# Flamingo layer on eight cores: order of the last pairs, weight units moved behind the output projection, and quantisation steps subtracted by TensorE

**Profiler page.** How to read it: one execution, slowest core, us unless ns; L and a number is a source line. 1 busy time by engine, 2 the same in 40 slices (tenths; PEclk the granted TensorE clock), 3 DMA queues, 4 the chain that set the end, 5 groups by cost and what they waited for, 6 DMA issues and landing times.

```text
span 174.6 us, 3390 instructions; the slowest of 8 cores (167.9 to 174.6 us)
## 1 busy us (share of the span) xinstructions
PE 134.9 (77%) x1010; PEld 97.8 (56%) x1012; DVE 126.4 (72%) x239; ACT 85.9 (49%) x137; POOL 61.3 (35%) x86
## 2 busy tenths in 40 slices
PE   3899599997399989596957997479993779638662
PEld 3788497864256858274843866436541635217252
DVE  2998676999936369379996999705018972999974
ACT  3042355455742696556983588834721524742110
POOL 3622611856052088304444043430000028524510
PEclk9999969999955799789996999957999969996999
DMA  5799795948986889993000000000000800000003
GB/s 125 188 230 319 199 248 155 179 138 248 241 201 195 159 238 294 288 282 125 0 4 2 0 4 0 2 0 4 0 0 13 358 25 0 2 0 0 2 0 120
DMA packets 9498, 20.02 MB, mean 115 GB/s; under 512 B 1518, under 2 KB 5000, under 8 KB 9289
## 3 DMA queue, kind: packets, MB, share of 16 engines
q1 hardware_dynamic: 6649, 11.16, 23.7%
q0 software_dynamic: 1584, 5.77, 12.0%
q10 hardware_dynamic: 1248, 2.89, 5.7%
HBM read 17.70 MB, written 2.11 MB: 113 GB/s over the span
## 4 chain that ended last, share of the span: by engine, by line
PE 48%; issue 17%; DVE 14%; DMA 8%; ACT 5%; POOL 3%; SPq 2%; DVEq 1%; ACTq 0%; POOLq 0%
DMA wq_sb<-in_wq 8%; PE ps L1175 7%; PE ps L1283 5%; PE ps L1392 5%; PE ps L1311 4%; PE ps L1251 4%; PE ps L1206 4%; PE ps L1176 3%; PE ps L1265 3%; PE ps L1191 3%; PE ps L1267 3%; ACT w_step L632 3%; PE ps L1306 2%; PE ps L1290 1%; DVE gu_rows L837 1%
## 5 line engine op out<-in xcount | busy, mean ns | idle before, releaser
L521 POOL TENSOR_SCALAR w_step<-w_step 128x1024 bf16<-128x1024 bf16 (+1 forms) x15 | 18.0, 1199 | 39.1 <-ACT w_step L632 38.8
L960 DVE TENSOR_REDUCE negmax<-ps 128x4 bf16<-128x1024 f32 x16 | 19.5, 1219 | 9.5 <-PE ps L1251 9.2
L1176 PE MATMUL ps<-minus_bf,w_step 128*128 128x128 bf16 x132 | 25.7, 230 | 0.0
L714 ACT ACTIVATE pT<-ps 128x1024 f32<-128x1024 f32 x16 | 16.3, 1021 | 10.4 <-PE ps L1267 10.4
L1185 PE MATMUL ps<-ident 128*128 128x128 f32 x92 | 14.8, 330 | 8.4 <-DVE pT L1085 2.8
L1175 PE MATMUL ps<-ident,gu_rows 128*128 128x128 f32 x88 | 18.8, 306 | 2.7 <-DVE gu_rows L837 1.5
L1185 PEld LDWEIGHTS ps<-ident 128*128 128x128 f32 x92 | 14.0, 241 | 9.3 <-issue 9.3
L1283 PE MATMUL ps<-pT,v_aug 128*17 128x256 f32 x128 | 10.7, 461 | 10.8 <-ACT token_cols L726 8.0
L837 DVE SCALAR_TENSOR_TENSOR gu_rows<-gu_rows,w_factor,w_step 128x512 f32<-128x512 f32 x22 | 17.5, 807 | 1.4 <-POOL w_step L521 1.4
L1265 PE MATMUL ps<-q_stack,k_stack 96*128 96x256 bf16 x64 | 17.7, 305 | 0.0
L1267 PE MATMUL ps<-ident_bf,negmax 128*128 128x128 bf16 x128 | 17.5, 237 | 0.0
(11 more groups left out here) (150 smaller groups left out, 275.6 us busy)
## 6 DMA issues: line engine op xcount, KB each, us to landing
d_rows<-in_w_down ACTq DMA_DIRECT2D x2, 704.0 KB, 9.8
rope_space<-in_w_down SPq DMA_DIRECT2D x2, 704.0 KB, 7.0
wq_sb<-in_wq SPq DMA_DIRECT2D x2, 512.0 KB, 12.2
wout_sb<-in_wout ACTq DMA_DIRECT2D x1, 1024.0 KB
k_scratch<-tail_space SPq DMA_DIRECT2D x6, 128.0 KB, 4.7
q_scratch<-tail_space SPq DMA_DIRECT2D x6, 128.0 KB, 2.9
k_stack<-k_scratch SPq DMA_DIRECT2D x6, 128.0 KB
q_stack<-q_scratch SPq DMA_DIRECT2D x6, 128.0 KB, 5.1
```

The source lines that it names most:

```text
L521: nc.gpsimd.tensor_scalar(step, step, STEP_CEILING, STEP_FLOOR, ALU.min, ALU.max).then_inc(w_floored_pool, 1)
L960: nc.vector.tensor_reduce(negmax[:, s % 2].rearrange("p g t -> p (g t)"), ps[:, S_BANK:S_BANK + 2].rearrange("p h (t n) -> p (h t) n", n=N ...
L1176: mm = nc.tensor.matmul(turned, step[:, src], minus_bf[:], start=False, stop=True)
```

**Timings so far.**

| what | value |
|---|---|
| time before, median of 3 (lowest, highest) | 174.81 us (173.44, 175.1) |
| the profiled execution's own time | 176.31 us |
| its span on the slowest core (core 2), granted clock 0.902 | 174.6 us |
| spans of the eight cores | 167.9 to 174.6 us |
| busy: TensorE, VectorE, ScalarE, GpSimd | 77%, 72%, 49%, 35% |
| chain that ended last, by engine | PE 48%, issue 17%, DVE 14%, DMA 8%, ACT 5%, POOL 3% |
| chain: starts of two successive weight blocks (L1175) at full clock | 121.25 and 121.43 us |
| last output projection ends, by the chain | 132.17 us |
| first product of the FFN (L1392) starts | 140.96 us |

**Task.**

```python
x = x + tanh(g_xattn[0]) * xattn(layernorm(x), ctx, pos, pos, Wq, Wkv, Wout, bout)
x = x + tanh(g_ffn[0]) * ffn(layernorm(x), w_gate, w_up, w_down, up_idx, down_idx)
...
# xattn: 32 heads of 16; q and k rotated by axial rope; softmax(q k^T / 4) v; then @ Wout + bout
# ffn (512 -> 1408 -> 512):
def _reorder_quantize_x(x, idx):
    scale = max(abs(x)) / (448 * 6)
    xr = (x / scale)[:, idx]
    scale_x = max(abs(xr), axis=1) / 448
    return fp8_e4m3(xr / scale_x), scale_x, scale
def _qlinear(qx, scale_x, scale, W, idx):
    Wr = W[:, idx]
    w_scale = max(abs(Wr), axis=1) / 448
    return qx * scale_x @ (fp8_e4m3(Wr / w_scale) * w_scale).T * scale
g = _qlinear(*quantised_x, w_gate); u = _qlinear(*quantised_x, w_up)
y = _qlinear(*quantised(silu(g) * u), w_down)
```

**Change tried.** In the loop, ScalarE copies a finished group of attention output ahead of its copies of weight pieces and its Abs passes. The exponents and the exponential of the last pair come at the end of slot 15, where before they had a slot 16. The last two w_down units are turned behind the whole output projection, and the 14 warming matmuls there are gone. The steps of h and t are bfloat16, scaled by 2^20 in the Abs pass; TensorE subtracts them while it transposes float32, so the separate subtractions of VectorE and GpSimd are gone. Transposes of t go in three pieces of up to 512 columns, where there were two of 5 and 6 blocks. In the tail VectorE takes tile 0 ahead of tile 1 and alternates tile 1's gate scaling with tile 0's maxima; ScalarE copies both tiles of hT ahead of any silu, and copies all pieces of tT.

```diff
-WARMING, WARMING_Q, WARMING_H, WARMING_T, WARMING_TURN = 12, 8, 14, 9, 3
-T_PIECES = [(0, 5), (5, IK - 5)]
+WARMING, WARMING_Q, WARMING_T = 12, 8, 9
+T_PIECES = [(lo // P, cols // P) for lo, cols in CHUNKS]
...
# ScalarE
-            for s in range(PAIRS + LAG):
+            for s in range(PAIRS):
...
-                copies(s)
-                steps(s)
                 k = quad_at(s, A_COPY)
                 if k is not None and k % 2:
                     copy_group(k // 2)
+                copies(s)
+                if s == PAIRS - LAG:
+                    exponentials(PAIRS - LAG)
+                steps(s)
                 k = quad_at(s, O_COPY)
                 if k is not None:
                     copy_values(k)
...
+            copies(PAIRS)
+            u = UNIT_OF["d", DK - 1]
+            copy_turned(u, 0)
+            abs_h(0)
+            copy_turned(u, 1)
+            abs_h(1)
+            copy_turned(u, 2)
             roots(1)
-            abs_h(0)
-            abs_h(1)
...
             for t in range(QT):
                 copy_h(t)
+            for t in range(QT):
                 silu(t)
-            for t in range(QT):
                 abs_t(t)
-            copy_t(0, 0)
-            copy_t(0, 1)
-            copy_t(1, 0)
+            copy_t(0)
+            copy_t(1)
...
# VectorE, h
+            add_attention(0)
+            statistics(0, 0)
+            add_attention(1)
+            statistics(0, 1)
+            statistics(1, 0)
+            centre(0)
+            maximum_h(0)
+            statistics(1, 1)
+            invert_h(0)
+            centre(1)
+            scale_h(0)
+            floor_h(0)
+            maximum_h(1)
+            sum_h(0)
+            invert_h(1)
+            roots(2)
+            scale_h(1)
+            floor_h(1)
             sum_h(1)
+            for step in range(3, LN_STEPS):
+                roots(step)
...
# VectorE, t
-            scale_gate(0)
-            scale_gate(1)
+            for n in range(len(CHUNKS)):
+                scale_gate(0, n)
             multiply_up(0, 0)
             multiply_up(0, 1)
             chunk_maximum(0, 0)
             multiply_up(0, 2)
+            scale_gate(1, 0)
             chunk_maximum(0, 1)
+            scale_gate(1, 1)
             chunk_maximum(0, 2)
+            scale_gate(1, 2)
+            maximum_t(0)
             multiply_up(1, 0)
...
-            cols = PIECE_COLS[1]
-            dve.wait_ge(t_summed[1], QT)
-            nc.vector.tensor_tensor(t_q[QT - 1][:, cols], t_sb[QT - 1][:, cols], t_step[QT - 1][:, cols], ALU.subtract).then_inc(t_quant[QT - 1][1], 1)
...
# TensorE
                 weights(s)
+                if s == PAIRS - LAG:
+                    exponents(PAIRS - LAG)
                 k = quad_at(s, VALUES)
                 if k is not None:
                     values(k)
             last = QUADS - 1
+            turn_values(last - 1)
             project_bias(1)
+            project_out(0, DK - 2)
+            project_out(1, 0)
             values(last)
-            weights(PAIRS + LAG)
-            project_out(1, 0)
+            project_out(1, 1)
+            pe.wait_ge(scales_set, 1)
+            nc.tensor.transpose(ps[0:SCALE_COLS, SCALES_BANK, 0:P], w_scale[:], ident[:]).then_inc(scales_turned, 1)
             turn_values(last)
-            project_out(1, 1)
+            project_out(1, DK - 2)
             turn_group(DK - 1)
-            project_out(1, DK - 2)
             project_out(0, DK - 1)
             project_out(1, DK - 1)
-            weights(PAIRS + LAG + 1)
+            weights(PAIRS)
+            weights(PAIRS + 1)
...
                 for k in range(DK):
-                    mm = nc.tensor.transpose(ps[:, H_BANKS[t]].bitcast(BF16)[:, k * P:(k + 1) * P], h_q[:, t, k * P:(k + 1) * P], ident_bf[:])
+                    turned, cols = ps[:, H_BANKS[t], k * P:(k + 1) * P], slice(k * P, (k + 1) * P)
+                    nc.tensor.matmul(turned, h[:, t, cols], ident[:], start=True, stop=False, is_transpose=True)
+                    mm = nc.tensor.matmul(turned, h_step[:, t, cols], minus_bf[:], start=False, stop=True)
...
             turn_t(0, 0)
+            turn_t(0, 1)
             down(0, 0)
-            turn_t(0, 1)
+            turn_t(0, 2)
             down(0, 1)
             turn_t(1, 0)
+            down(0, 2)
             turn_t(1, 1)
-            warm(WARMING_TURN, RESULT_BANKS[-1])
-            for n in range(1, len(RESULTS)):
-                down(n, 0)
-                down(n, 1)
+            down(1, 0)
+            down(2, 0)
+            turn_t(1, 2)
+            for piece in range(1, len(T_PIECES)):
+                down(1, piece)
+                down(2, piece)
```

More of the change, by code:

```diff
@@ L319, in flamingo_layer @@
         h_floored, h_summed, h_turned, h_copied = (sem("h_" + n) for n in ("floored", "summed", "turned", "copied"))
-        h_quant = [sem(f"h_quant{t}") for t in range(QT)]
         g_full, g_scaled, silu_done, silu_scaled = sem("g_full"), sem("g_scaled"), sem("silu_done"), sem("silu_scaled")
         u_full, t_set, t_max, t_inverted, t_scaled = (sem(n) for n in ("u_full", "t_set", "t_max", "t_inverted", "t_scaled"))
[L323 to L326, removed]
+        t_part_max, t_abs, t_floored, t_summed, t_turned, t_copied = (sem("t_" + n) for n in ("part_max", "abs", "floored", "summed", "turned", "copied"))
         y_full, y_scaled, y_added, stored = sem("y_full"), sem("y_scaled"), sem("y_added"), sem("stored")
@@ L782, in abs_t, with copy_t @@
                     act.wait_ge(t_set, t * len(CHUNKS) + n + 1)
[L783 to L793, removed]
+                    nc.scalar.activation(t_step[t][:, lo:lo + cols], t_sb[t][:, lo:lo + cols], ACT.Abs, scale=STEP_SHIFT).then_inc(t_abs, 1)
+            def copy_t(t):
+                for n, (lo, cols) in enumerate(CHUNKS):
+                    piece = t * len(CHUNKS) + n
+                    act.wait_ge(t_turned, piece + 1)
+                    nc.scalar.copy(tT[t][:, lo:lo + cols], ps[:, TT_BANKS[piece % 2], 0:cols]).then_inc(t_copied, 1)
+            copies(PAIRS)
[5 more added lines that the diff above has]
+            copy_turned(u, 2)
             roots(1)
-            abs_h(0)
-            abs_h(1)
             nc.scalar.activation(unused[:, 4:5], gates[:, 0:1], ACT.Silu)
@@ L840, in weights @@
             def weights(s):
+                if s == SCALES_AT:
+                    dve.wait_ge(w_max, len(UNITS))
+                    nc.vector.tensor_scalar(w_scale[:], w_amax[:], 1.0 / FP8_MAX, None, ALU.mult).then_inc(scales_set, 1)
                 for u in at(MAX_AT, s):
@@ L980, in _, with add_attention @@
                 weights(s)
-            dve.wait_ge(gate_set, 1)
-            for t in range(QT):
+            def add_attention(t):
                 dve.wait_ge(out_full, t + 1)
@@ L988, in _, with statistics, centre, maximum_h @@
                                                op0=ALU.mult, op1=ALU.add).then_inc(x2_set, 1)
[L989 to L995, removed]
+            def statistics(t, step):
+                dve.wait_ge(x2_set, t + 1)
+                layer_norm(dve, 1, t, step, x_sb)
+            def centre(t):
+                dve.wait_ge(ln_done[1][t], 2)
                 nc.vector.tensor_scalar(h[:, t], x_sb[:, t], mv[:, 1, t, 0:1], None, ALU.subtract).then_inc(h_set, 1)
-            for t in range(QT):
+            def maximum_h(t):
                 dve.wait_ge(h_set, t + 1)
                 nc.vector.tensor_reduce(h_amax[:, t, 0:1], h[:, t], AX.X, ALU.max, apply_absolute_value=True).then_inc(h_max, 1)
-            for t in range(QT):
+            def invert_h(t):
                 dve.wait_ge(h_max, t + 1)
                 nc.vector.reciprocal(h_amax[:, t, 1:2], h_amax[:, t, 0:1]).then_inc(h_inverted, 1)
-            for t in range(QT):
+            def scale_h(t):
                 dve.wait_ge(h_inverted, t + 1)
-                nc.vector.tensor_scalar(h_amax[:, t, 3:4], h_amax[:, t, 1:2], FP8_MAX * STEP_SHIFT, None, ALU.mult).then_inc(h_scaled, 1)
                 nc.vector.tensor_scalar(h_amax[:, t, 2:3], h_amax[:, t, 1:2], FP8_MAX, None, ALU.mult).then_inc(h_scaled, 1)
@@ L1040, in _, with scale_gate @@
             nc.vector.tensor_scalar(gates[:, 1:2], gates[:, 1:2], 1.0 / FP8_MAX, None, ALU.mult).then_inc(gate_scaled, 1)
[L1042 to L1048, removed]
+            def scale_gate(t, n):
+                lo, cols = CHUNKS[n]
+                dve.wait_ge(scales_in["gate"], 16)
+                dve.wait_ge(g_full, t * len(CHUNKS) + n + 1)
+                nc.vector.tensor_tensor(gate_sb[t][:, lo:lo + cols], ps_g[:, lo:lo + cols], gate_scale[:, lo:lo + cols],
+                                        ALU.mult).then_inc(g_scaled, 1)
             def chunk_maximum(t, n):
@@ L1079, in scale_t, with floor_t, sum_t @@
                                         ALU.mult, ALU.mult).then_inc(t_scaled, 1)
[L1081 to L1092, removed]
+            def floor_t(t):
```

(74 more changed lines are left out.)

82 lines of the change are left out of this document (26 added, 56 removed).

**Predicted.** TensorE's program order was taken to bound the kernel up to the end of the output projection (132.17 us), VectorE behind it. Gains of 6 + 1.2 + 2.5 sum to 9.7 us, from 174.8 to 165.3 us, range 162 to 169.5 us.

**After the run.** New time over old: 0.968, so faster.

The changed kernel takes 172.44 us (median of 20 runs, 167.56 to 174.51), the kernel before 175.91 us (median of 20, 173.44 to 180.89). The ratio of the times is 0.968, 95% interval 0.963 to 0.973, which is 5.6 us of 175.91.

A forecast was written before the change was run, and what follows sets the result against it.

The forecast's parts named there:

- The attention stretch: Up to the end of the output projection: 9.8 us leave, a new wait of some 2.4 us comes; net gain 6 us.
- one wait of 3.46 us: Attention stretch: TensorE idles 3.46 us for a copy behind ScalarE's Abs pass; the copy now comes first.
- the slow clock behind it: After that idle time the clock is 0.53 for 5.7 us, costing about 2.5 us against full speed.
- The weight blocks: 22 blocks of the last two w_down units, 3.8 us of an almost full TensorE, move under VectorE's LayerNorm.
- The new wait: Quad 6's values copied behind the last Abs pass of 1.47 us: some 2.4 us, perhaps a slow clock again.
- The h stage: Subtraction of 0.68 us and tile 1's work ahead of tile 0's transposes go; float32 transposes take 0.3 more; gain 1.2 us.
- The tail: Last subtraction and part of the flooring go, last copy becomes three blocks; gain 2.5 us, as smaller pieces cost extra instructions.
- The wait of silu behind the copy of tile 1's h: Tail: tile 0's first multiplication starts sooner, but silu waits and the same work fills VectorE; counted as nothing.
- VectorE's 2.10 us subtraction: Tail: the last subtraction, 2.10 us, goes; part of the 2.5 us gain.
- The strongest way to the other side: TensorE, unwarmed and idling, runs output projection and all products at half clock: 176 us; slower by over 1% had chance 0.02.

**Why the prediction was right in direction and wrong in size.**

The changed kernel took 172.44 us; 165.3 us had been forecast, with 169.5 us as the upper end. The main cause of the measured gain is one move on ScalarE: the copy of a finished attention group now stands ahead of the copies of weight pieces and of the Abs passes. In the kernel before, TensorE's values waited 8.0 us in three slots for that copy. With this move alone in the kernel before, the time falls to 0.958 of it (0.950 to 0.967); with the move alone undone in the changed kernel, it is 1.009 of the kernel before (1.000 to 1.018). The whole change gives 0.968 (0.963 to 0.973), 5.6 us, where 9.7 us had been summed. Most of what is missing was lost behind the first product of the FFN, where 2.5 us of gain had been forecast and 2.25 us of loss were measured.

- **The attention stretch, forecast 6 us of gain.** The last group transpose starts 6.15 us sooner, so the sum came out, but by luck and not by its terms. The forecast took one wait of 3.46 us, with the slow clock behind it (2.5 us), and 3.8 us for the 22 weight blocks that leave TensorE's path, less 2.4 us for a new wait. That is 7.4 us; the 1.4 us down to 6 are left for a slow clock, and the forecast does not say so. The copy stood behind the Abs pass in two earlier slots too (2.3 and 2.2 us), which one line of the list of waits says: 8.0 us, 3 times, longest 3.5. The early copy alone brings that transpose forward by 6.45 us with all weight blocks still in place.
- **The weight blocks, forecast 3.8 us.** Moving them behind the output projection adds nothing to the early copy: the last group transpose starts at 119.0 us with the copy alone and at 119.3 us in the changed kernel. Without the early copy it brings nothing either: 125.45 us, as before. Inside the new order the blocks do weigh: put back there, that transpose starts 3.5 us later, at 122.8 us. So the other changes in this stretch cost about what the blocks gave (122.8 - 119.0 = 3.8 us). No run separates them, but the traces show part of it: the new order has a longer wait (1.95 us, where the early copy alone has 0.46 or 1.07), a clock that falls on many cores, and one more product of the output projection ahead of that transpose, about 1 us. The term itself was small: in the trace of the kernel before the two units fill 120.24 to 122.53 us and 124.57 to 126.83 us, 4.55 us, since there are gaps between their pieces. The blocks had been counted as path time because TensorE looked busy there; that only shows what the engine did, not that its order without them is as tight.
- **The new wait, forecast 2.4 us, perhaps with a slow clock.** It measured 1.95 us, and the slow clock came on many cores. On the slowest core of the changed kernel the granted clock stayed at 1.00, TensorE's level of 2.4 GHz. But in the traces of four kernels with the same code up to there 21 of 32 cores have a mean clock of 0.77 to 0.88 from the last row maximum to the last group transpose, and take 13.8 to 15.8 us for it where the others take 12.2 to 12.55. The 2.5 us for the slow clock before the change were read from one core: in that stretch five cores of the kernel before have a mean clock of 0.82 to 0.91 and three have 1.00; in the changed kernel three have 0.77 to 0.88 and five 1.00.
- **The h stage, forecast 1.2 us, measured 0.3 us** (start to the first product 6.45 us less, to the last group transpose 6.15 us less). The step that failed is that only VectorE's subtraction was followed. The change put ScalarE's square roots behind more of VectorE's work, and the load of silu's table, 1.28 us, behind them, just ahead of the copy of tile 0's transposes. Those were done at 131.37 us and copied from 132.29 us. With the load moved behind the copy (in a kernel that also had silu of tile 0 first and no warming, both later), the stretch from tile 0's sum to the copy falls from 2.68 to 1.85 us; it was 2.5 us before. The float32 transposes took 0.87 us, 0.5 more than the bfloat16 ones, where 0.3 more had been counted. The Trainium skill, page "ScalarE: Activation LUTs", section "What ACT_TABLE_LOAD costs", gives about 1283 ns for the load, which this trace shares (1.28 us), and a drain of about 1380 ns with it; here the next instruction of ScalarE started 1.29 us after the load did, so the drain is not seen.
- **The tail, forecast 2.5 us of gain, measured 2.25 us of loss.** The steps that failed are two terms put at nothing, and both cost time.
  - The wait of silu behind the copy of tile 1's h was seen, and counted as nothing because VectorE would be full anyway. It was not: VectorE waited 3.10 us for GpSimd, which waited for silu, and by the median over the cores tile 0's flooring came 16.4 us behind the first product, 13.6 us before. With silu of tile 0 put back ahead of that copy, first product to end fell from 34.45 to 31.5 us.
  - The nine warming products ahead of the transposes of t were left out of the sum. Before, they ran while VectorE summed and GpSimd subtracted the first piece (the subtraction from 158.08 us for 1.54 us, the warming from 156.76 us for 3.38 us). With the subtraction gone nothing hides them: the piece was summed at 151.90 us and its transposes began at 154.30 us. Without them the first transpose came 2.3 us sooner, but the transposes then ran at a clock of 0.50 to 0.60 for 4 us, and 1.0 us was left of it.
  - Dropping VectorE's 2.10 us subtraction did shorten the end: from the first transpose of t to the last addition of a result it is 10.9 us, 12.4 before. The losses are larger.
- **The strongest way to the other side, everything from the output projection on at half clock, 176 us,** came about in part. From the first product to tile 0's flooring the clock was 1.00 on five cores and 0.90 to 0.91 on three before, and is 0.80 to 0.82 on seven of eight cores now. What that costs was not measured in the changed kernel. In the kernel with silu of tile 0 first, the table load behind the copy and no warming, one core had 1.00 there and five 0.80 to 0.82: 12.4 us against 14.4 to 14.8 from the first product to the flooring. The change also dropped 14 warming products ahead of the transposes of h; whether that lowered the clock stays open, as no run put them back.

Of 9.7 us, then, 6.15 + 0.3 - 2.25 = 4.2 us are seen by stages, 4.55 us in the median span of the cores (a sum of medians isn't the median of the sum) and 5.6 us in the time of the slowest core. The forecast also started from 174.8 us, where the kernel before has 175.91 us over 20 runs; that moves the number by 1.1 us and not the reason.

**What to carry to other kernels.**

Read the list of waits with its counts before a single timeline: "8.0, 3, 3.5" (total us, times, longest) says that a copy in a bad place is paid three times, and moving it was worth more (6.45 us) than the 22 weight blocks taken out of TensorE's stretch (nothing on top of it). A short copy that another engine waits for goes ahead of long passes that nobody waits for yet, in every engine's program order; the change itself broke that rule twice on ScalarE, with the table load and with silu. When a step is dropped, look at what used to run beside it, here the warming, since that is what the path then meets.

**What the runs showed of the hardware.**

- Whether warming TensorE pays depends on what runs beside it. With nothing hiding it and at half clock it cost 1.0 us of the changed kernel; with silu of tile 0 first, leaving it out gave 32.4 us from first product to end where it had been 31.5 us with it (the load of silu's table also differed; it ended 1.15 us into this stretch, and ScalarE then waited 1.39 us for VectorE all the same). From the first flooring to the first transpose it is 2.45 us without the nine products, 2.8 us with them at clock 1.00 and 4.4 us at 0.62. The Trainium skill, page "TensorE: Matmul & The Clock Gate", section "What's actually happening", says that the throttled clock is the default and activity releases it; the trace agrees, with 0.50 over the warming and 0.96 over what follows it.
- The same gap doesn't lower the clock on every core. All eight cores of the kernel before wait 3.46 us at the same place; up to the last group transpose five then show a mean clock of 0.82 to 0.91 and three 1.00. With the new wait, 1.95 us on most cores, 21 of 32 cores of four traces show 0.77 to 0.88 and 11 show 1.00. With the early copy alone, where it is 0.46 or 1.07 us, all eight show 1.00. A price for the clock read from one core is a price for that core.
- Flooring 1408 numbers of t in bfloat16 took VectorE 0.59 us in one instruction; in float32, in two, it had taken 1.08 us for tile 0 and 2.25 us for tile 1.
